# Keys, values and queries of layers 1 to 3 leave PSUM by ScalarE alone, in whole banks

## The chip, the cores and the metric

One Trainium2 chip. The kernel runs on all 8 cores, each with 2 of the 16 batch items and its own copy of the weights, and no core talks to another. The metric is the device time of one execution in microseconds, that of the slowest core; lower is better.

## The reference

Four attention layers follow each other, each adding to the residual `x` of 16 x 256 x 256 floats. Layer 0 normalises `x` (RMS) and attends with 16 heads of 16 columns to 77 context vectors of 512 columns, with 4 key and value heads. Layers 1 to 3 have one form, with 16 heads of 64:

```python
q = hidden_states @ Wq              # 256 -> 1024
k = encoder_hidden_states @ Wk      # 512 -> 1024
v = encoder_hidden_states @ Wv      # 512 -> 1024
logits = jnp.einsum('bhqd,bhkd->bhqk', q, k) * scale
logits = logits + col_bias[None, None, :, :]
probs = jax.nn.softmax(logits, axis=-1)
out = jnp.einsum('bhqk,bhkd->bhqd', probs, v)
out = out @ Wo + bo + residual
```

The last three lines stand shortened. The context is the same in all layers, so keys and values of layer l+1 can be computed while layer l still runs; queries need the residual of the layer before.

## The kernel before, in words

Each layer is 8 steps on a core: 2 batch items, 2 halves of the heads, 2 tiles of 128 queries. A step computes scores (TensorE, `score`, L541 and L546; L537 in layer 0), the row maximum and the difference (VectorE, `shift`, L820 and L825), the exponent (ScalarE, L728 or L730), the sum and its reciprocal (VectorE, `totals`, L832 and L834) and the product (GpSimd, L952 or L960). Two steps later TensorE transposes the probabilities (`turn0` L576, `turn` L559, `rest` L566). In layer 0 they are then multiplied with the values (`heads0`, L587) and projected (L620). In layers 1 to 3 values times output weights are formed first (`u_jobs` L487, `u_rest_job` L501), and `attend` (L607) multiplies the turned probabilities with that, in three products of high and low parts, so both `u` and `pT` leave PSUM as a high part by ScalarE (L698) and a low part by VectorE (L802). `result` (L841, L843) adds to the residual, and ScalarE and GpSimd split it again (L734, L980).

Keys and values (`kv_job`, L458) and queries (`q_job`, L471) of layers 1 to 3 are computed in couples: one job fills one PSUM bank with two blocks of 154 columns (keys, values) or 256 columns (queries). There are 4 jobs of keys, 4 of values and 8 of queries in each of the three layers: 48 in all. Each job leaves in halves. ScalarE waits for `filled` and copies the first half (`first_keys` L694, `first_values` L687 with two small copies L690, `first_half` L710). VectorE waits for `hi_done` of the same job, that is, until ScalarE is through, and copies the second (`second_keys` L796, `second_values` L789 with two copies L792, `second_half` L812).

The order of everything is one hand-written list, `program_order` (L70) with `last_steps` (L159). Every engine walks through it and takes its own part, so it is also the order of each engine's queue. In layer 0 the eight steps carry the 4 key jobs of layer 1 and three of the 4 value jobs as fill, and TensorE's scores come ahead of the transposes. The last fill of a step stands behind that step's exponent and sum. The second halves of the keys thus stand in VectorE's queue between the reciprocal of one step and the maximum of the next.

All jobs in `JOBS` (L179) share the three banks of `work` in turn. A job may begin when the job three places before it has been emptied (`begin`, `emptied`, L407 to L419): for a job in `SECOND` that is VectorE's counter `lo_done`, for one in `SCALAR_ALONE` (L181) ScalarE's `hi_done`. Both counters count through the list in order. The scores of a head group wait in the same way for their keys and queries (L525), `u_jobs` and `u_rest_job` for their values (L479, L497).

Weights for the next layer are loaded by SyncE, and each layer's query weights are split into a high part (ScalarE, `wq_hi_part`, L718, two halves) and a low part (GpSimd, L975). In the list these splits (`wq`) stand behind the key or query jobs of their step. VectorE also builds the mask tables of the next layer in steps 4 and 5 (`keys_named` L888, `keys_suppressed` L898).

Of the kernel before, what the change touches and what calls it, by code (L numbers as in the profile page):

```python
# [23 lines left out]
ALU = mybir.AluOpType  # L24
# [155 lines left out]
JOB = {step: n for n, step in enumerate(s for s in ORDER if s[1] in JOBS)}  # L180
SCALAR_ALONE = ("v0", "turn0", "pv0")  # L181
SECOND = {step: n for n, step in enumerate(s for s in JOB if s[1] not in SCALAR_ALONE)}
# [8 lines left out]
def build(nc, keys_in, scaled_in, queries_in, values_in, wkv, wq, wo, masks, tokens, out_dram):  # L191
    with ExitStack() as ctx:
# [213 lines left out]
        def _(pe):  # L406
# [69 lines left out]
            def u_jobs(l, b, m):  # L476

                out = [begin((l, "u", (b, m, swapped))) for swapped in range(2)]
                pe.wait_ge(lo_done, SECOND[l, "v", 2 * m + 1] + 1)  # L479
                if b == 0 and m == 0:  # L480
                    pe.wait_ge(wo_in, 16 * l)
                for i in range(2):
                    for swapped in range(2):
                        j = m * HP + 2 * i + swapped
                        for s in range(2):
                            rows, at = slice(s * HD, (s + 1) * HD), slot_of(s, swapped) * MAIN
                            last = nc.tensor.matmul(out[swapped][at:at + MAIN, i * C:(i + 1) * C],  # L487
                                                    vt[rows, j, b * SK:b * SK + MAIN], wo_sb[rows, j, :],
                                                    start=True, stop=True)
                        if i == 1:  # L490
                            last.then_inc(filled, 1)

            def u_rest_job(l, b):
                out = begin((l, "u_rest", b))
                if b == 0:
                    pe.wait_ge(wo_in, 16 * l)
                    pe.wait_ge(lo_done, SECOND[l, "v", COUPLES - 1] + 1)  # L497
                for m in range(2):
# [15 lines left out]
            def score(l, k):  # L514
# [8 lines left out]
                elif k % QT == 0:  # L523

                    pe.wait_ge(lo_done, max(SECOND[l, "q", (b, 2 * m + 1)], SECOND[l, "k", 2 * m + 1]) + 1)  # L525
                if n == 1:
# [134 lines left out]
        def _(act):  # L661
# [19 lines left out]

            def first_values(l, i):

                if (l, i) == (1, 0):
                    act.wait_ge(zeroed, 2)
                ps = couple(l, "v", i)
                nc.scalar.copy(vt[:, 2 * i, :], bank((l, "v", i))[:, 0:KEYS])  # L687
                for t in range(2):
                    at = slot_of(0, t) * REST
                    last = nc.scalar.copy(vr[0:HD, 2 * i + t, :, at:at + REST], ps[0:HD, t, :, MAIN:SK])  # L690
                last.then_inc(hi_done, 1)

            def first_keys(l, i):
                nc.scalar.mul(kt[l % 2][:, 2 * i, :], bank((l, "k", i))[:, 0:KEYS], SCALE).then_inc(hi_done, 1)  # L694

# [4 lines left out]
            def first_half(l, kind, i):  # L700

                ps = bank((l, kind, i))
                if kind == "k0":
                    act.wait_ge(lo_done, SECOND[0, "k0", 0] + 1)
                    ins = nc.scalar.mul(k0_sb, pair_of(ps[:, 0:2 * KEYS])[:, :, SK:KEYS], SCALE0)
                elif kind == "q0":
                    ins = nc.scalar.copy(q0_sb[:, i, 0:SQ], ps[:, 0:SQ])
                else:
                    b, i = i
                    ins = nc.scalar.copy(q_sb[:, 2 * i, tokens_of(b)], ps[:, 0:SQ])  # L710
                ins.then_inc(hi_done, 1)
# [40 lines left out]
            for l, kind, i in ORDER:  # L752
                if kind in JOBS:
                    act.wait_ge(filled, JOB[l, kind, i] + 1)
                    if kind == "k":
                        first_keys(l, i)
                    elif kind == "v":
                        first_values(l, i)
                    elif kind in ("k0", "q0", "q"):
                        first_half(l, kind, i)  # L760
# [16 lines left out]
        def _(dve):  # L777
# [5 lines left out]

            def second_values(l, i):

                if (l, i) == (1, 0):
                    dve.wait_ge(zeroed, 2)
                ps = couple(l, "v", i)
                nc.vector.tensor_copy(vt[:, 2 * i + 1, :], bank((l, "v", i))[:, KEYS:2 * KEYS])  # L789
                for t in range(2):  # L790
                    at = slot_of(1, t) * REST
                    last = nc.vector.tensor_copy(vr[HD:P, 2 * i + t, :, at:at + REST], ps[HD:P, t, :, MAIN:SK])  # L792
                last.then_inc(lo_done, 1)

            def second_keys(l, i):
                nc.vector.tensor_scalar(kt[l % 2][:, 2 * i + 1, :], bank((l, "k", i))[:, KEYS:2 * KEYS], SCALE, None,  # L796
                                        ALU.mult).then_inc(lo_done, 1)

            def lo_part(l, kind, i):
# [4 lines left out]
            def second_half(l, kind, i):  # L804

                ps = bank((l, kind, i))[:, SQ:2 * SQ]
                if kind == "q0":
                    dst = q0_sb[:, i, SQ:2 * SQ]
                else:
                    b, i = i  # L810
                    dst = q_sb[:, 2 * i + 1, tokens_of(b)]
                nc.vector.tensor_copy(dst, ps).then_inc(lo_done, 1)  # L812

# [90 lines left out]
            for l, kind, i in ORDER:  # L904
# [5 lines left out]
                elif (l, kind, i) in SECOND:  # L910
                    if (kind, i) == ("q0", 0):
                        squares()
                    dve.wait_ge(hi_done, JOB[l, kind, i] + 1)
                    if kind == "k":
                        second_keys(l, i)
                    elif kind == "v":
                        second_values(l, i)
                    elif kind in ("q0", "q"):
                        second_half(l, kind, i)
# [184 lines left out]
```

## Time and profile before

| | |
|---|---|
| times of the runs shown | median 240.66 us, 240.45 to 256.72, 3 runs |
| the profiled execution: its own time | 239.22 us |
| its span, slowest core (core 2) | 237.5 us |
| spans of the 8 cores | 236.3 to 237.5 us |
| mean granted TensorE clock of the cores | 0.991 to 1.000 |
| instructions on core 2 | 6110 |

The own time is what the metric counts. The span runs from the first to the last instruction of the core, and the views of the trace are measured from its start. Engines are PE (TensorE matmul), PEld (its weight load), DVE (VectorE), ACT (ScalarE) and POOL (GpSimd). A matmul's end is modelled, so the start of the next one tells more about TensorE's pace than the end shown.

### The profile page before, as it was taken

Reading aid. Unit: us, or ns where it says so; the run is one execution under the profiler, and the core shown is the slowest. Engines: PE = TensorE matmul, PEld = TensorE weight load, DVE = VectorE, ACT = ScalarE, POOL = GpSimd, SP = SyncE. Lnnn points to the kernel's source line nnn. Section 1 sums busy time; section 2 is a strip of 40 time slices with the busy share of each in tenths; the row PEclk is TensorE's granted clock in tenths of the full one; section 3 lists DMA queues with packets and bytes.
Section 4 is the critical chain, followed back from the end, with each engine's and each line's share of the span. In section 5 each row is a group of like instructions: output and inputs, shape, how many; then the busy total and the mean of one; then the engine's idle time right before and its main releaser. Section 6 shows DMA issues by size and latency. Waiting matters only on the chain.

```text
span 237.5 us, 6110 instructions; the slowest of 8 cores (236.3 to 237.5 us)
## 1 busy us (share of the span) xinstructions
PE 222.6 (94%) x2592; PEld 192.2 (81%) x2592; DVE 157.8 (66%) x310; ACT 96.5 (41%) x212; POOL 75.2 (32%) x124
## 2 busy tenths in 40 slices
PE   7899997999799999899999999999999989999794
PEld 6577785798479889699899688996998979886594
DVE  0379898545676657885475766677655869569951
ACT  2424864335533336432442532446224334336340
POOL 6342563321234024821202332353402222122220
PEclk9999999999979999999999999999999999999999
DMA  6990446507300400013247600050314000000101
GB/s 167 271 335 36 179 127 229 179 0 217 141 3 0 179 3 0 3 29 150 58 149 262 244 3 0 3 179 0 110 70 161 18 3 3 1 3 3 44 0 47
DMA packets 3819, 21.44 MB, mean 90 GB/s; under 512 B 452, under 2 KB 976, under 8 KB 1488
## 3 DMA queue, kind: packets, MB, share of 16 engines
q1 hardware_dynamic: 3744, 21.03, 26.5%
q8 instruction: 21, 0.34, 0.6%
q14 instruction: 6, 0.05, 0.1%
q10 hardware_dynamic: 48, 0.01, 0.0%
HBM read 20.52 MB, written 0.52 MB: 89 GB/s over the span
## 4 chain that ended last, share of the span: by engine, by line
PE 68%; DVE 20%; ACT 4%; DMA 3%; issue 2%; POOL 1%; SPq 0%; DVEq 0%; ACTq 0%
PE work L458 17%; PE out_ps L607 17%; PE work L471 15%; PE work L487 4%; PE scores L546 4%; DVE ex L825 3%; DVE top L820 3%; DVE total L832 3%; DVE u_lo L802 3%; DMA x<-queries_in 3%; PE work L559 2%; PE out_ps L620 2%; DVE pT_lo L802 2%; PE scores L541 2%; DVE x L843 2%
## 5 line engine op out<-in xcount | busy, mean ns | idle before, releaser
L960 POOL TENSOR_TENSOR probs<-ex,recip 128x512 f32<-128x512 f32 x24 | 25.5, 1062 | 106.2 <-DVE recip L834 106.2
L458 PE MATMUL work<-k_words,wkv_sb 128*128 128x154 f32 x384 | 55.0, 297 | 0.9 <-DVE u_lo L802 0.5
L458 PEld LDWEIGHTS work<-k_words,wkv_sb 128*128 128x128 f32 x384 | 51.1, 189 | 3.6 <-DVE u_lo L802 0.9
L607 PE MATMUL out_ps<-pT_hi,u_hi 128*128 128x256 f32 x120 | 35.2, 293 | 0.0
L607 PE MATMUL out_ps<-pT_lo,u_hi 128*128 128x256 f32 x120 | 33.9, 282 | 0.0
L607 PE MATMUL out_ps<-pT_hi,u_lo 128*128 128x256 f32 x120 | 33.8, 282 | 0.0
L832 DVE TENSOR_REDUCE total<-ex 128x8 f32<-128x616 f32 x32 | 25.4, 794 | 12.1 <-ACT ex L730 9.2
L730 ACT ACTIVATE ex<-ex 128x616 f32<-128x616 f32 x24 | 17.2, 718 | 29.8 <-DVE ex L825 29.8
L471 PE MATMUL work<-x_hi,wq_hi 128*128 128x256 f32 x96 | 28.5, 296 | 0.6 <-ACT vr L690 0.6
L825 DVE TENSOR_TENSOR ex<-scores,top 128x616 f32<-128x616 f32 x32 | 25.6, 800 | 3.1
L802 DVE TENSOR_TENSOR u_lo<-work,u_hi 128x512 fp32r<-128x512 f32 x30 | 19.3, 679 | 12.3 <-ACT u_hi L698 12.3
L471 PE MATMUL work<-x_lo,wq_hi 128*128 128x256 f32 x96 | 27.1, 282 | 0.0
L471 PE MATMUL work<-x_hi,wq_lo 128*128 128x256 f32 x96 | 27.1, 282 | 0.0
L820 DVE TENSOR_REDUCE top<-scores 128x8 f32<-128x616 f32 x32 | 25.3, 791 | 2.2 <-PE scores L546 1.5
L802 DVE TENSOR_TENSOR pT_lo<-work,pT_hi 128x512 fp32r<-128x512 f32 (+1 forms) x36 | 20.4, 597 | 6.2 <-ACT pT_hi L698 6.1
L607 PEld LDWEIGHTS out_ps<-pT_hi,u_hi 128*128 128x128 f32 x120 | 22.9, 191 | 1.6 <-issue 0.8
L698 ACT CAST u_hi<-work 128x512 fp32r<-128x512 f32 x30 | 16.2, 587 | 16.9 <-PE work L487 16.2
L607 PEld LDWEIGHTS out_ps<-pT_lo,u_hi 128*128 128x128 f32 x120 | 22.9, 191 | 0.0
L607 PEld LDWEIGHTS out_ps<-pT_hi,u_lo 128*128 128x128 f32 x120 | 22.9, 191 | 0.0
L698 ACT CAST pT_hi<-work 128x512 fp32r<-128x512 f32 (+1 forms) x36 | 17.4, 518 | 8.7 <-PE work L559 8.1
L471 PEld LDWEIGHTS work<-x_hi,wq_hi 128*128 128x128 f32 x96 | 18.2, 190 | 3.0 <-issue 2.0
L812 DVE COPY q_sb<-work 128x256 f32<-128x256 f32 x26 | 10.8, 415 | 13.8 <-ACT q_sb L710 12.6
(101 smaller groups left out, 341.6 us busy)
## 6 DMA issues: line engine op xcount, KB each, us to landing
wkv_sb<-wkv SPq DMA_DIRECT2D x12, 1024.0 KB, 6.2
wq_sb<-wq SPq DMA_DIRECT2D x3, 1024.0 KB, 10.6
wo_sb<-wo SPq DMA_DIRECT2D x3, 1024.0 KB, 6.1
x<-queries_in SPq DMA_DIRECT2D x1, 512.0 KB, 6.5
out<-x SPq DMA_DIRECT2D x4, 128.0 KB, 1.8
k_words<-keys_in SPq DMA_DIRECT2D x1, 436.0 KB, 4.6
v_words<-values_in SPq DMA_DIRECT2D x1, 387.0 KB, 8.0
scaled_words<-scaled_in SPq DMA_DIRECT2D x1, 257.0 KB, 5.3
```

What stands on the lines that cost most here:

```text
L458: last = nc.tensor.matmul(out[:, j * KEYS:(j + 1) * KEYS], wkv_sb[n % 2][:, e, at:at + P], ctx_sb[:, e, :], start=(e == 0), stop=(e == ET ...
L471: last = nc.tensor.matmul(out[:, t * SQ:(t + 1) * SQ], wp[:, c, j * P:(j + 1) * P], xp[:, c, tokens_of(b)], start=(c == 0 and n == 0), sto ...
L487: last = nc.tensor.matmul(out[swapped][at:at + MAIN, i * C:(i + 1) * C], vt[rows, j, b * SK:b * SK + MAIN], wo_sb[rows, j, :], start=True, ...
L607: last = nc.tensor.matmul(out_ps[:, c, :], up[:, b, m * HT + t, cs], pp[s % 2][:, t, :], start=(m == 0 and c == 0 and t == 0 and i == 0), ...
L698: nc.scalar.copy(dst, src).then_inc(hi_done, 1)
L730: nc.scalar.activation(e, e, ACT.Exp).then_inc(exped, 1)
L802: nc.vector.tensor_tensor(dst, src, hi.bitcast(F32), ALU.subtract).then_inc(lo_done, 1)
L812: nc.vector.tensor_copy(dst, ps).then_inc(lo_done, 1)
L820: nc.vector.tensor_reduce(t, s, AX.X, ALU.max).then_inc(maxed, 1)
L825: nc.vector.tensor_tensor(ex[n % 3][:].rearrange("p (a h n) -> p a h n", a=2, n=SK), s, t.unsqueeze(3).to_broadcast((P, 2, HH // 2, SK)), ...
L832: nc.vector.tensor_reduce(total[n % 2][:], heads(ex[n % 3][:]), AX.X, ALU.add).then_inc(totalled, 1)
L960: nc.gpsimd.tensor_tensor(main, e[:, :, :, 0:MAIN], r.unsqueeze(3).to_broadcast((P, HP, 2, MAIN)), ALU.mult)
```

## The change

The three kinds of job join `SCALAR_ALONE`, and with that leave `SECOND`. ScalarE copies the whole bank: keys in one instruction of 308 columns, queries in one of 512, values in one of 308 and four small ones in place of two. VectorE's three functions for them go (the halves of layer 0's own queries, L808, stay), and every wait on `lo_done` for these jobs becomes one on `hi_done`. The order of the list, the banks, the matmuls and the transfers are as before.

```diff
--- before.py
+++ after.py
@@ -178,7 +178,7 @@
 ORDER = program_order()
 JOBS = ("q0", "k0", "v0", "turn0", "pv0", "q", "k", "v", "u", "u_rest", "turn", "rest")
 JOB = {step: n for n, step in enumerate(s for s in ORDER if s[1] in JOBS)}
-SCALAR_ALONE = ("v0", "turn0", "pv0")
+SCALAR_ALONE = ("v0", "turn0", "pv0", "k", "v", "q")
 SECOND = {step: n for n, step in enumerate(s for s in JOB if s[1] not in SCALAR_ALONE)}
 BY_JOB = list(JOB)
 
@@ -476,7 +476,7 @@
             def u_jobs(l, b, m):
 
                 out = [begin((l, "u", (b, m, swapped))) for swapped in range(2)]
-                pe.wait_ge(lo_done, SECOND[l, "v", 2 * m + 1] + 1)
+                pe.wait_ge(hi_done, JOB[l, "v", 2 * m + 1] + 1)
                 if b == 0 and m == 0:
                     pe.wait_ge(wo_in, 16 * l)
                 for i in range(2):
@@ -494,7 +494,7 @@
                 out = begin((l, "u_rest", b))
                 if b == 0:
                     pe.wait_ge(wo_in, 16 * l)
-                    pe.wait_ge(lo_done, SECOND[l, "v", COUPLES - 1] + 1)
+                    pe.wait_ge(hi_done, JOB[l, "v", COUPLES - 1] + 1)
                 for m in range(2):
                     for t in range(HP):
                         j = m * HP + t
@@ -522,7 +522,7 @@
                         pe.wait_ge(k0_spread, m + 1)
                 elif k % QT == 0:
 
-                    pe.wait_ge(lo_done, max(SECOND[l, "q", (b, 2 * m + 1)], SECOND[l, "k", 2 * m + 1]) + 1)
+                    pe.wait_ge(hi_done, max(JOB[l, "q", (b, 2 * m + 1)], JOB[l, "k", 2 * m + 1]) + 1)
                 if n == 1:
                     pe.wait_ge(ms_done, 1)
                 if n >= 2:
@@ -679,19 +679,27 @@
                     act.wait_ge(attended, b)
                 nc.scalar.copy(o0[:, m, :], bank((0, "pv0", s))[:, 0:SQ]).then_inc(hi_done, 1)
 
-            def first_values(l, i):
+            def values(l, i):
 
                 if (l, i) == (1, 0):
                     act.wait_ge(zeroed, 2)
                 ps = couple(l, "v", i)
-                nc.scalar.copy(vt[:, 2 * i, :], bank((l, "v", i))[:, 0:KEYS])
-                for t in range(2):
-                    at = slot_of(0, t) * REST
-                    last = nc.scalar.copy(vr[0:HD, 2 * i + t, :, at:at + REST], ps[0:HD, t, :, MAIN:SK])
+                nc.scalar.copy(vt[:, 2 * i:2 * i + 2, :].rearrange("p j n -> p (j n)"),
+                               bank((l, "v", i))[:, 0:2 * KEYS])
+                for s in range(2):
+                    rows = slice(s * HD, (s + 1) * HD)
+                    for t in range(2):
+                        at = slot_of(s, t) * REST
+                        last = nc.scalar.copy(vr[rows, 2 * i + t, :, at:at + REST], ps[rows, t, :, MAIN:SK])
                 last.then_inc(hi_done, 1)
 
-            def first_keys(l, i):
-                nc.scalar.mul(kt[l % 2][:, 2 * i, :], bank((l, "k", i))[:, 0:KEYS], SCALE).then_inc(hi_done, 1)
+            def keys(l, i):
+                nc.scalar.mul(kt[l % 2][:, 2 * i:2 * i + 2, :].rearrange("p j n -> p (j n)"),
+                              bank((l, "k", i))[:, 0:2 * KEYS], SCALE).then_inc(hi_done, 1)
+
+            def queries(l, b, i):
+                nc.scalar.copy(q_sb[:, 2 * i:2 * i + 2, tokens_of(b)], pair_of(bank((l, "q", (b, i))))
+                               ).then_inc(hi_done, 1)
 
             def hi_part(l, kind, i):
                 dst, src = parts(l, kind, i, pT_hi, u_hi, x_hi)
@@ -703,11 +711,8 @@
                 if kind == "k0":
                     act.wait_ge(lo_done, SECOND[0, "k0", 0] + 1)
                     ins = nc.scalar.mul(k0_sb, pair_of(ps[:, 0:2 * KEYS])[:, :, SK:KEYS], SCALE0)
-                elif kind == "q0":
+                else:
                     ins = nc.scalar.copy(q0_sb[:, i, 0:SQ], ps[:, 0:SQ])
-                else:
-                    b, i = i
-                    ins = nc.scalar.copy(q_sb[:, 2 * i, tokens_of(b)], ps[:, 0:SQ])
                 ins.then_inc(hi_done, 1)
 
             def wq_hi_part(l, c):
@@ -753,10 +758,12 @@
                 if kind in JOBS:
                     act.wait_ge(filled, JOB[l, kind, i] + 1)
                     if kind == "k":
-                        first_keys(l, i)
+                        keys(l, i)
                     elif kind == "v":
-                        first_values(l, i)
-                    elif kind in ("k0", "q0", "q"):
+                        values(l, i)
+                    elif kind == "q":
+                        queries(l, *i)
+                    elif kind in ("k0", "q0"):
                         first_half(l, kind, i)
                     elif kind == "v0":
                         values0()
@@ -781,21 +788,6 @@
                 dst, src, mask = on_blocks(src, 0, m)
                 return nc.vector.scalar_tensor_tensor(dst, src, SCALE0, mask, ALU.mult, ALU.mult)
 
-            def second_values(l, i):
-
-                if (l, i) == (1, 0):
-                    dve.wait_ge(zeroed, 2)
-                ps = couple(l, "v", i)
-                nc.vector.tensor_copy(vt[:, 2 * i + 1, :], bank((l, "v", i))[:, KEYS:2 * KEYS])
-                for t in range(2):
-                    at = slot_of(1, t) * REST
-                    last = nc.vector.tensor_copy(vr[HD:P, 2 * i + t, :, at:at + REST], ps[HD:P, t, :, MAIN:SK])
-                last.then_inc(lo_done, 1)
-
-            def second_keys(l, i):
-                nc.vector.tensor_scalar(kt[l % 2][:, 2 * i + 1, :], bank((l, "k", i))[:, KEYS:2 * KEYS], SCALE, None,
-                                        ALU.mult).then_inc(lo_done, 1)
-
             def lo_part(l, kind, i):
                 dst, src = parts(l, kind, i, pT_lo, u_lo, x_lo)
                 hi, _ = parts(l, kind, i, pT_hi, u_hi, x_hi)
@@ -804,12 +796,7 @@
             def second_half(l, kind, i):
 
                 ps = bank((l, kind, i))[:, SQ:2 * SQ]
-                if kind == "q0":
-                    dst = q0_sb[:, i, SQ:2 * SQ]
-                else:
-                    b, i = i
-                    dst = q_sb[:, 2 * i + 1, tokens_of(b)]
-                nc.vector.tensor_copy(dst, ps).then_inc(lo_done, 1)
+                nc.vector.tensor_copy(q0_sb[:, i, SQ:2 * SQ], ps).then_inc(lo_done, 1)
 
             def shift(l, k):
 
@@ -911,11 +898,7 @@
                     if (kind, i) == ("q0", 0):
                         squares()
                     dve.wait_ge(hi_done, JOB[l, kind, i] + 1)
-                    if kind == "k":
-                        second_keys(l, i)
-                    elif kind == "v":
-                        second_values(l, i)
-                    elif kind in ("q0", "q"):
+                    if kind == "q0":
                         second_half(l, kind, i)
                         if (kind, i) == ("q0", 0):
                             mean_squares()
```

## Rows read from the trace of the kernel before

All rows are of core 2, the slowest.

**Rows 1.** The page, busy time, share of the span and instructions of each engine

```profile
PE 222.6 (94%) x2592; PEld 192.2 (81%) x2592; DVE 157.8 (66%) x310; ACT 96.5 (41%) x212; POOL 75.2 (32%) x124
```

**Rows 2.** Waits of TensorE: us in total, times, longest us

```profile
PE work L487 <- DVE pT_lo L802: 3.1, 2, 1.7
...
PE scores L541 <- DVE q_sb L812: 1.2, 3, 0.5
PE work L587 <- DVE vr L792: 1.2, 1, 1.2
```

**Rows 3.** Windows: stretch, its us, busy PE PEld DVE ACT POOL, PEclk, DMA share, GB/s

```profile
16.00:40.00 24.00, 22.34 (x174) 17.42 (x174) 22.24 (x42) 13.39 (x26) 11.65 (x8) 1.00 0.48 167
60.00:80.00 20.00, 18.04 (x246) 14.68 (x242) 13.26 (x25) 8.09 (x18) 5.95 (x11) 0.91 0.18 65
```

**Rows 4.** Timeline in layer 0, two key jobs' banks: start us, us, instruction, idle before it

```profile
18.62 1.10 PE L576 MATMUL work<-ident,probs 128*77 128x128 f32 x8
...
19.71 0.27 DVE L796 TENSOR_SCALAR kt<-work 128x154 f32<-128x154 f32 x1
...
19.89 0.79 DVE L820 TENSOR_REDUCE top<-scores 128x8 f32<-128x616 f32 x1
20.03 2.37 PE L458 MATMUL work<-k_words,wkv_sb 128*128 128x154 f32 x16 [0.32 <-DVE kt L796]
...
23.05 1.10 PE L576 MATMUL work<-ident,probs 128*77 128x128 f32 x8
...
23.98 2.27 PE L458 MATMUL work<-k_words,wkv_sb 128*128 128x154 f32 x16
...
31.94 1.10 PE L576 MATMUL work<-ident,probs 128*77 128x128 f32 x8
...
32.85 0.27 DVE L796 TENSOR_SCALAR kt<-work 128x154 f32<-128x154 f32 x1
...
33.17 2.37 PE L458 MATMUL work<-k_words,wkv_sb 128*128 128x154 f32 x16
```

**Rows 5.** Timeline in layer 0, the bank of the first value job

```profile
35.58 0.29 ACT L687 COPY vt<-work 128x154 f32<-128x154 f32 x1
...
36.19 1.10 PE L576 MATMUL work<-ident,probs 128*77 128x128 f32 x8
...
37.87 0.28 DVE L789 COPY vt<-work 128x154 f32<-128x154 f32 x1
...
38.48 0.80 DVE L820 TENSOR_REDUCE top<-scores 128x8 f32<-128x616 f32 x1
38.50 1.07 PE L587 MATMUL work<-pT,v_pad 77*32 77x256 f32 x16 [1.22 <-DVE vr L792]
```

**Rows 6.** Groups of ScalarE by shape: busy us, mean ns | idle us before, releasers

```profile
L698 ACT CAST u_hi<-work 128x512 fp32r<-128x512 f32 x30 | 16.2, 587 | 16.9 <-PE work L487 16.2 <-PE work L501 0.7
...
L710 ACT COPY q_sb<-work 128x256 f32<-128x256 f32 x24 | 9.0, 373 | 20.8 <-PE work L471 20.7
...
L687 ACT COPY vt<-work 128x154 f32<-128x154 f32 x12 | 3.5, 288 | 17.3 <-PE work L458 17.3
L690 ACT COPY vr<-work 64x26 f32<-64x26 f32 x24 | 3.0, 178 | 0.0
```

**Rows 7.** Timeline in layer 1, queries to the scores that need them

```profile
78.87 0.37 ACT L710 COPY q_sb<-work 128x256 f32<-128x256 f32 x1 [1.07 <-PE work L471]
...
79.27 0.42 DVE L812 COPY q_sb<-work 128x256 f32<-128x256 f32 x1 [1.01 <-ACT q_sb L710]
...
79.75 0.33 PE L541 MATMUL scores<-key_is,penalty 64*64 64x308 bf16 x4 [0.48 <-DVE q_sb L812]
```

**Rows 8.** Timeline in layer 1, queries ahead of the split of the weights

```profile
88.54 0.37 ACT L710 COPY q_sb<-work 128x256 f32<-128x256 f32 x1 [1.11 <-PE work L471]
...
88.81 1.05 ACT L718 CAST wq_hi<-wq_sb 128x1024 fp32r<-128x1024 f32 x1
...
99.94 0.66 PE L559 MATMUL work<-ident,probs 128*128 128x128 f32 x4 [0.66 <-DVE u_lo L802]
```

## The prediction

> **What bounds the kernel now.** I read the page first, and there the busy times of the engines [rows 1]: TensorE works for 94% of the span and ScalarE for 41%, so the change moves work onto an engine with room, and can win only what TensorE now loses in waiting. The page says how much, not where. The second view is the waits, those of TensorE alone [rows 2]. Its largest wait, 3.1 us in two places, is for the low parts of turned probabilities behind a chain of maximum, exponent and sum; no key, value or query stands in that chain and the change doesn't touch it. Two entries are the change's own: 1.2 us in three places in which scores wait for VectorE's half of the queries, and 1.2 us in one place in which layer 0's product with the values waits for VectorE's small copies of the values.
>
> The third view is the windows [rows 3]. From 16 to 40 us, the end of layer 0's eight steps, VectorE is busy 22.24 of 24.00 us, as much as TensorE with 22.34. This is the only stretch where VectorE is full; in the layers behind it both second halves and everything else have room. So I looked at layer 0 in the timeline, for places where a bank was held only because VectorE came late to it [rows 4, 5].
>
> **The change part by part.**
>
> First the price of a whole bank on ScalarE. The trace has no such copy of queries, but it has casts of the same 512 columns out of the same banks at 587 ns, and halves of 256 at 373 ns [rows 6]: 0.84 ns for each further column. A whole bank of queries is thus about 0.59 us, and one of 308 columns about 0.42 us, against 0.29 us for 154. From both sides: not below one half (0.37 us, 0.29 us), since the whole holds it, and not above two halves (0.75 us, 0.58 us). I take 0.59 and 0.42, by the row of the same size. What counts for the next instruction in the queue is less than the duration, since they overlap: behind a half of 256 the next starts 0.27 us after it [rows 8], where the half's own duration is 0.37. So a whole bank holds ScalarE's queue for about 0.22 us longer than a half. A values job has a 308-column copy and four small ones; with 178 ns each and the overlap the two small ones now add some 0.25, so four add 0.5 and the whole is about 0.87 us from start to end (0.29 at least, 2 x 0.29 + 4 x 0.18 = 1.29 us at most).
>
> The halves of now don't run side by side, though they are on two engines: VectorE's starts after ScalarE's is done. In layer 1 the half on ScalarE begins at 78.87, VectorE's at 79.27, it ends at 79.69, and the scores begin at 79.75 [rows 7], 0.88 us after the first copy. With one copy of 0.59 us and the same 0.06 us behind it they begin 0.65 us after it: 0.23 us saved where scores wait for them. With the dearest copy, 0.75 us, it would be 0.07.
>
> Here the Trainium skill speaks against the change, in Perfetto Trace Analysis, Optimizing Scalar/DVE Operations: where ScalarE and VectorE aren't full but leave bubbles on other engines, smaller instructions may let work finish sooner. By that the two halves should release the scores first; the row shows the opposite here, since the second waits for the first, and the gain would turn to a loss only if the halves overlapped.
>
> The skill's ScalarE: Activation LUTs, Rules for kernel authors, also wants plain multiplications and additions on VectorE, as faster per element. Its budget for a tight path, about 0.3 us and 0.83 ns an element, would make 512 columns an estimated 0.72 us; the measured cast of that size, 0.59 us, decides, and by the page's estimate the saving above would be 0.10 us.
>
> Now layer 0. When a second half of the keys is behind the reciprocal in VectorE's queue, the bank is free only after it. The first key job: TensorE's transposes start at 18.62, and the next key job, which needs that bank, at 20.03, right after VectorE's copy of 19.71 to 19.98. Without a wait the next group starts 0.93 us after such transposes begin, as at 23.05 and 23.98 [rows 4]. That makes 19.55, so 0.48 us are lost. The idle column says 0.32, as the modelled end of the matmuls hides the rest. The fourth key job: transposes at 31.94, VectorE's copy from 32.85 to 33.12, the next job at 33.17 instead of 32.87: 0.30 us. The first value job: ScalarE takes its half at 35.58, but VectorE is in its mask table and the sum of the step and takes the other only at 37.87; L587 starts at 38.50 instead of 36.19 + 0.93 = 37.12 [rows 5]: 1.38 us. With ScalarE alone the values would be out 0.87 us after 35.58, at 36.45, before 37.12, and even the dear 1.29 us gives 36.87. Sum 2.16 us.
>
> Would VectorE then be the next one late? Its own queue gets shorter too. A key's half moves the next maximum by 19.89 - 19.71 = 0.18 us [rows 4], four times, and the value's three copies by 38.48 - 37.87 = 0.61 us [rows 5]: 1.33 us. TensorE gains 2.16, that is 0.83 more. The maximum of the step behind starts at 38.48, while its scores had been there for 2 us (TensorE made them before the transposes of 36.19), and the next scores need only the difference of two steps before. I take it that this lead covers the 0.83 us, and keep 1.33 as the lower end. It isn't below that, because nothing is added to VectorE; the upper end is 2.16 and a small rest from the other banks, 2.4.
>
> Of the three waits of scores for queries I count two at 0.23 us, together 0.46. The third is in the last layer, where the next thing needed is the turned probabilities, which stand behind the same copies in ScalarE's queue: what scores win there the product behind them doesn't, so 0 (between -0.1 and 0.24).
>
> What ScalarE gets is charged where someone waits for it. In layer 1 the second copy of queries at 88.54 has the split of the weights (1.05 us) right behind it [rows 8], and behind that come the turned probabilities, VectorE's low parts, maximum, exponent and sum up to TensorE's wait of 0.66 us at 99.94. There the 0.22 us arrive in full. The same pair in layer 2 has no wait of TensorE for that chain at its end: it hides under `attend` and key matmuls. Elsewhere the longer copies stand ahead of exponents and high parts whose users are steps away: a value job delays the following instruction of ScalarE by 0.39 us, and TensorE uses what comes of it one or two steps, 4 us or more, later. I cost these at nothing; if that cover were gone, 12 value jobs would cost 0.39 us each (the second rival).
>
> The removed waits, semaphores and VectorE instructions outside layer 0 are worth nothing by themselves, as VectorE has 30% free there. SyncE's loads hang on `filled`, TensorE's own progress, and start earlier with it; no queue gets a new transfer, and no transfer's wait is among TensorE's behind layer 0.
>
> Sum: -2.16 - 0.46 + 0.22 = -2.40 us. The profiled execution would go from 239.22 to 236.8 us, its span from 237.5 to 235.1. The runs shown have their median 1.44 us above that execution, so the forecast is 240.66 - 2.40 = 238.3 us, 1.0% less.
>
> **The rivals.**
>
> *VectorE gives back the lead* (chance 0.17). For: it is full up to 40 us, and maximum, difference, exponent and sum are a chain which the change shortens by 1.33 us only. Against: that chain has a step of slack to TensorE. If it binds, and if ScalarE's whole copies cost their upper bound (0.07 instead of 0.23 in two places), the sum is -1.33 - 0.14 + 0.3 = -1.2: 239.5 us, and with a little more lost, up to 240.2.
>
> *ScalarE becomes the late engine* (chance 0.09), the case on the other side. Place: the value jobs, in all layers, where five instructions stand ahead of an exponent or a high part. It decides from the point where what TensorE needs of that exponent comes less than 0.39 us before it is used. Then 12 x 0.39 = 4.7 us are added, and with the 2.4 won: 242.9 us, slower by 0.9%. For: the chain from 88.54 to 99.94 shows that TensorE does wait at the end of a queue of ScalarE. Against: ScalarE idles before most of these copies.
>
> *The clock* (chance 0.09). Between 60 and 80 us the granted clock is 0.91 [rows 3]: before it fell TensorE stood idle in the first of its two waits for turned probabilities [rows 2], and behind that it ran at the lower of its two levels, 1.2 GHz, for a while. A clock at full speed in those 20 us is worth at most 0.09 x 20 = 1.8 us. The change doesn't take that wait away, but the cores' mean clocks differ, 0.991 to 1.000, so the dip isn't on all of them and can go or come; all cores without one, and layer 0's gain in full, gives 237.0 us. A dip more on the slowest core gives 239.5 to 240.
>
> *The change doesn't do what it says* isn't likely: banks are told free by the same list that decides who empties them, so once a kind is ScalarE's alone, TensorE no longer waits for VectorE.
>
> **How the numbers follow.** Forecast 238.3 us with chance 0.65, its own range 237.6 to 239.3. Range for 8 in 10: from 237.0, the clock's good case, to 240.4, which takes in VectorE's case and leaves out ScalarE's and small drifts. A measurement of this kernel can tell about 2% from no change, 4.8 us. No case gives so much faster except a saving that I have not seen: 0.04. Slower by over 2% needs ScalarE late and a clock that falls too: 0.03. Within 2%: 0.93.
>
> **What would show it.** In the profile of the changed kernel: the three waits of TensorE in layer 0 on VectorE's keys and values are gone, and L587's second group starts near 36.3 instead of 38.50; scores in layers 1 and 2 wait some 0.25 us on ScalarE instead of 0.48 on VectorE; the wait at the end of layer 1 is near 0.9 instead of 0.66 us; VectorE's busy time is down by some 20 us and ScalarE's up by about 12; the waits of 3.1 us stay as they are. I would be wrong if TensorE waited for exponents or high parts in new places, if VectorE were TensorE's releaser from 36 to 48 us, or if the copies of 512 columns took much over 0.6 us.

## The result, and the profile after

The changed kernel takes 237.76, 237.73 and 237.46 us, where the kernel before took 240.66 and 240.45 (executions in which some cores were disturbed and slower, as the 256.72 us shown above and one of 254.49 us of the changed kernel, are left out of all comparisons): a ratio of 0.988 (0.985 to 0.991), 1.2% or 2.9 us less. The forecast was 238.3 us. The prediction called everything within 2% "no change"; the interval lies wholly below 1, so this is a change, and that bound was too coarse.

The busy line on the page of the changed kernel:

```profile
PE 220.6 (93%) x2592; PEld 191.1 (81%) x2592; DVE 137.6 (58%) x238; ACT 107.2 (45%) x236; POOL 75.1 (32%) x124
```

VectorE has gone from 157.8 to 137.6 us and from 310 to 238 instructions, ScalarE from 96.5 to 107.2 us [rows 1]. TensorE's work is the same. TensorE's waits (us in total, times, longest):

```profile
PE work L487 <- DVE pT_lo L794: 3.1, 2, 1.7
PE work L426 <- DMA x<-queries_in: 2.8, 1, 2.8
PE work L559 <- DVE u_lo L794: 1.7, 3, 0.9
PE work L566 <- DVE u_lo L794: 1.3, 2, 0.8
...
PE scores L541 <- ACT q_sb L701: 0.5, 2, 0.2
PE work L501 <- DVE pT_lo L794: 0.4, 1, 0.4
```

The two entries which were the change's own [rows 2] are gone: no wait for the small copies of values, and the scores now wait for ScalarE, 0.24 us in two places, not 0.5. The 3.1 us for turned probabilities stand as they were. L559 has grown from 1.5 to 1.7 us, and L501, in the last layer, has come in with 0.4. L566 is no growth: it has 1.3 us on core 3 of the kernel before too, which like this core keeps its clock throughout. The 2.8 us before L426 are the arrival of `x` on this core, and have nothing to do with the change: the first query matmul starts at 10.38 us here and at 8.36 on the core shown before. So spans of cores are no good ruler for effects of some tenths. Below, positions are counted from the start of the first L426 on the same core, and ends (of the last matmul) are taken from a core at a mean clock of 0.997 or more. On that ruler the cores of one kernel agree within 0.1 us. A core with a dip of the granted clock, as core 2 of the kernel before (0.54 and 0.60 of full speed in the two stretches from 66 to 70 us, near the lower level of 1.2 GHz, behind 1.48 us in which TensorE waited), ends 1.0 us later than the others, at 226.0 instead of 225.0.

| us from L426 | second L587 | first L471 | last L487 | last matmul ends |
|---|---|---|---|---|
| before | 30.1 | 39.7 | 215.4 | 225.0 |
| changed | 27.9 | 37.4 | 212.9 | 222.5 |

All but some 0.2 of the 2.5 us are won before the first query of layer 1. Layer 0 in the timeline of the changed kernel, the stretches of [rows 4] and [rows 5]:

```profile
20.64 1.10 PE L576 MATMUL work<-ident,probs 128*77 128x128 f32 x8
...
21.58 2.27 PE L458 MATMUL work<-k_words,wkv_sb 128*128 128x154 f32 x16
...
37.10 0.52 ACT L693 COPY vr<-work 64x26 f32<-64x26 f32 x4
...
37.24 1.10 PE L576 MATMUL work<-ident,probs 128*77 128x128 f32 x8
...
38.27 1.07 PE L587 MATMUL work<-pT,v_pad 77*32 77x256 f32 x16
```

The key job at 21.58 starts 0.94 us behind the transposes, where it had started 1.41 behind, and L587 starts 1.03 behind them, where it had been 2.31. ScalarE's four small copies of the values begin at 37.10 and end at 37.62, 0.65 us before L587 starts. The copies by form:

```profile
L701 ACT COPY q_sb<-work 128x512 f32<-128x512 f32 x24 | 14.1, 587 | 16.7 <-PE work L471 16.5
...
L697 ACT ACTIVATE kt<-work 128x308 f32<-128x308 f32 x12 | 5.1, 425 | 14.2 <-PE work L458 14.2
L687 ACT COPY vt<-work 128x308 f32<-128x308 f32 x12 | 5.0, 413 | 14.2 <-PE work L458 14.2
```

587 ns for a whole bank of queries, 425 and 413 for 308 columns: the sizes that the prediction took. The hand-over to the scores [rows 7], and ScalarE's queue through the split of the weights [rows 8]:

```profile
77.70 0.59 ACT L701 COPY q_sb<-work 128x512 f32<-128x512 f32 x1 [0.85 <-PE work L471]
...
78.33 0.33 PE L541 MATMUL scores<-key_is,penalty 64*64 64x308 bf16 x4 [0.24 <-ACT q_sb L701]
```

```profile
87.13 0.59 ACT L701 COPY q_sb<-work 128x512 f32<-128x512 f32 x1 [0.90 <-PE work L471]
...
87.61 1.05 ACT L723 CAST wq_hi<-wq_sb 128x1024 fp32r<-128x1024 f32 x1
...
98.75 0.66 PE L559 MATMUL work<-ident,probs 128*128 128x128 f32 x4 [0.87 <-DVE u_lo L794]
```

The scores start 0.63 us after the copy began (0.88 before); the split starts 0.48 us behind the copy (0.27 before), and the wait at the end of layer 1 is 0.87 us (0.66 before).

### The profile page after: what moved, and what is told of

It reads as the page before. It is cut to its first block, busy times and chain, and to the rows that moved or that the text cites. A ratio compares the mean times of both kernels' runs of the same rounds, so it can differ in the third digit from the quotient of the medians.

```text
span 236.0 us, 6061 instructions; the slowest of 8 cores (234.4 to 236.0 us)
## 1 busy us (share of the span) xinstructions
PE 220.6 (93%) x2592; PEld 191.1 (81%) x2592; DVE 137.6 (58%) x238; ACT 107.2 (45%) x236; POOL 75.1 (32%) x124
## 4 chain that ended last, share of the span: by engine, by line
PE 63%; DVE 22%; ACT 5%; DMA 4%; issue 3%; POOL 2%; SPq 0%; DVEq 0%; POOLq 0%; ACTq 0%
PE out_ps L607 17%; PE work L471 15%; PE work L458 15%; PE work L487 4%; DVE ex L812 4%; DVE total L819 4%; PE scores L546 4%; DMA x<-queries_in 4%; DVE top L807 4%; DVE u_lo L794 3%; PE work L559 2%; DVE pT_lo L794 2%; PE scores L541 2%; DVE x L830 2%; ACT ex L733 1%
## 5 line engine op out<-in xcount | busy, mean ns | idle before, releaser
L458 PE MATMUL work<-k_words,wkv_sb 128*128 128x154 f32 x384 | 54.8, 297 | 0.5 <-DVE u_lo L794 0.3
L458 PEld LDWEIGHTS work<-k_words,wkv_sb 128*128 128x128 f32 x384 | 51.2, 189 | 2.7 <-DVE u_lo L794 0.9
L471 PE MATMUL work<-x_hi,wq_hi 128*128 128x256 f32 x96 | 28.4, 296 | 0.6 <-POOL x_lo L963 0.6
L471 PE MATMUL work<-x_lo,wq_hi 128*128 128x256 f32 x96 | 27.1, 282 | 0.0
L471 PE MATMUL work<-x_hi,wq_lo 128*128 128x256 f32 x96 | 27.1, 282 | 0.0
L701 ACT COPY q_sb<-work 128x512 f32<-128x512 f32 x24 | 14.1, 587 | 16.7 <-PE work L471 16.5
L471 PEld LDWEIGHTS work<-x_hi,wq_hi 128*128 128x128 f32 x96 | 18.2, 190 | 3.0 <-issue 2.7
```

The costliest lines, as they stand in the source:

```text
L458: last = nc.tensor.matmul(out[:, j * KEYS:(j + 1) * KEYS], wkv_sb[n % 2][:, e, at:at + P], ctx_sb[:, e, :], start=(e == 0), stop=(e == ET ...
L471: last = nc.tensor.matmul(out[:, t * SQ:(t + 1) * SQ], wp[:, c, j * P:(j + 1) * P], xp[:, c, tokens_of(b)], start=(c == 0 and n == 0), sto ...
L701: nc.scalar.copy(q_sb[:, 2 * i:2 * i + 2, tokens_of(b)], pair_of(bank((l, "q", (b, i))))).then_inc(hi_done, 1)
```

## The experiments

Every ratio is to the kernel before, run on the same chip, with its 95% interval. Positions are on the ruler above. Where only a kind or some steps are whole, `SECOND` is built by a function of the step, and the waits ask `SECOND` which counter to use; of these edits only the deciding line is shown.

**Keys and values alone.** Queries stay in halves:

```diff
+def alone(step):
+    l, kind, i = step
+    return kind in SCALAR_ALONE or kind in ("k", "v")
...
+SECOND = {step: n for n, step in enumerate(s for s in JOB if not alone(s))}
```

> Keys and values of layers 1 to 3 leave by ScalarE alone, queries in halves by both engines as before. Counted from the start of L426 on the same core, the first query matmul of layer 1 (L471) stands at 39.66 us in the kernel before and 37.40 in the changed one. My theory (the gain is made in layer 0, by banks of keys and values that come free earlier): 37.4 here too, the waits of scores for queries back at 0.48 us on VectorE, the wait of L559 at the end of layer 1 back at 0.66, and a ratio to before near 0.990. Rival (the gain is spread over all layers, by VectorE being relieved of 10 us of query copies): the ratio stays well above 0.990, near 0.995.

Measured: ratio 0.991 (0.988 to 0.993), L471 at 37.4 us, last matmul at 222.8. Two waits of TensorE (L574 is L559 of the other kernels, L556 is L541):

```profile
PE work L574 <- DVE u_lo L843: 1.5, 3, 0.7
PE scores L556 <- DVE q_sb L853: 1.2, 3, 0.5
```

Both waits are back where they were, and the gain of layer 0 is whole. What the queries bring in all three layers, on top of that, is the rest, 0.3 us.

**Queries alone.** The other way round.

> Queries of layers 1 to 3 leave by ScalarE alone, keys and values in halves as before. Theory: L471 stays at 39.66 us behind L426, the two waits of scores for queries fall from 0.48 to 0.24 us, the wait of L559 at the end of layer 1 rises from 0.66 to 0.87, so about 0.3 us less in all, a ratio of 0.999 that no timing tells from 1. Rival (queries carry half of the gain or more, as half of VectorE's relief is theirs): 0.994.

Measured: ratio 1.000 (0.998 to 1.002), L471 at 39.7, last matmul at 224.9 where 224.7 was expected. Waits of one core at full clock (L602 is L587, L473 is L458):

```profile
PE work L574 <- DVE u_lo L843: 1.7, 3, 0.9
...
PE work L602 <- DVE vr L833: 1.2, 1, 1.2
...
PE work L473 <- DVE kt L837: 0.3, 1, 0.3
```

Layer 0 keeps its waits for banks of values and keys, and alone the queries bring 0.1 us. The rival, that VectorE's relief of some 10 us in the layers behind is worth something by itself, falls: those 10 us had no user.

**Halves, but both on ScalarE.** The merging goes, the hand-over stays away:

```diff
-                nc.scalar.copy(q_sb[:, 2 * i:2 * i + 2, tokens_of(b)], pair_of(bank((l, "q", (b, i))))
-                               ).then_inc(hi_done, 1)
+                for t in range(2):
+                    last = nc.scalar.copy(q_sb[:, 2 * i + t, tokens_of(b)],
+                                          bank((l, "q", (b, i)))[:, t * SQ:(t + 1) * SQ])
+                last.then_inc(hi_done, 1)
```

Keys and values are split in the same way.

> As the changed kernel, but ScalarE takes each bank in two instructions, one for each half, so what goes is the hand-over to VectorE and what stays away is the merging. From the starts of neighbouring copies (0.27 us behind one of 256 columns, 0.18 behind one of 154) two halves end 0.64 us after the first starts, against 0.59 for the whole. Theory (the hand-over to VectorE's queue is what cost): scores wait 0.29 us for queries, 0.05 more than with whole banks, L471 at 37.4 us behind L426, ratio near 0.988. Rival (whole banks are what wins, by the fixed cost of an instruction): ScalarE is 24 x 0.16 + 24 x 0.17 = 8 us busier, scores wait 0.4 us or more, and half of the gain is gone, ratio 0.994.

Measured: ratio 0.990 (0.987 to 0.994), L471 at 37.4, last matmul at 222.8. The wait of the scores, and ScalarE's copies of queries:

```profile
PE scores L541 <- ACT q_sb L704: 0.6, 2, 0.3
```

```profile
77.21 0.65 ACT L704 COPY q_sb<-work 128x256 f32<-128x256 f32 x2 [0.79 <-PE work L471]
...
77.91 0.33 PE L541 MATMUL scores<-key_is,penalty 64*64 64x308 bf16 x4 [0.30 <-ACT q_sb L704]
```

```profile
L704 ACT COPY q_sb<-work 128x256 f32<-128x256 f32 x48 | 15.5, 376 | 15.6 <-PE work L471 15.4
```

48 copies of 376 ns, and still the scores wait only 0.3 us; they start 0.70 us after the first copy began. So nearly all of the gain comes from taking the second half out of VectorE's queue; whole banks bring 0.3 of the 2.5 us.

**VectorE kept as busy as before.** At the places of layer 1's keys and values VectorE waits as it did, and works on a tile of its own (the lines that make the tile are left out):

```diff
+                elif kind in ("k", "v") and l == 1:
+                    dve.wait_ge(hi_done, JOB[l, kind, i] + 1)
+                    at = 3 * (i + COUPLES * (kind == "v"))
+                    for n, width in enumerate((KEYS, 2 * REST, 2 * REST)[:1 if kind == "k" else 3]):
+                        nc.vector.tensor_reduce(spare_top[:, at + n:at + n + 1], spare[:, 0:width], AX.X, ALU.max)
                 elif kind == "scores":
```

> As the changed kernel, but at each place where VectorE took a half of layer 1's keys and values it still waits for ScalarE and then works as long on a tile of its own (a maximum over 154 columns, and for values two more over 26), which nobody waits for. The banks come free as in the changed kernel, the relief of VectorE's queue in layer 0 is taken back. Theory as in the prediction (the lead of TensorE covers VectorE, the gain is the banks' release alone): L587's second group stays at 27.9 us and L471 at 37.4 us behind L426. Rival (VectorE's shorter queue is needed too, since the residual of layer 0 stands in that queue behind the values of the last step): L587's second group at 27.9 too, but L828 starts only when VectorE is through with that work, 34.6 us behind L426 in place of 33.0, and L471 stands near 39.0; layer 0's gain falls from 2.26 to some 0.6 us.

Measured: ratio 0.989 (0.987 to 0.992), L587 at 28.0, L471 at 37.5, last matmul at 222.7 us. Its timeline (L426 starts at 9.90, L831 is the addition to the residual, L474 the first query matmul):

```profile
43.28 0.43 DVE L916 TENSOR_REDUCE spare_top<-spare 128x1 f32<-128x154 f32 x3
...
43.63 0.75 DVE L831 TENSOR_TENSOR x<-out_ps,x 128x256 f32<-128x256 f32 x2
...
47.40 0.36 PE L474 MATMUL work<-x_hi,wq_hi 128*128 128x256 f32 x1 [0.57 <-POOL x_lo L973]
```

The three idle instructions push the residual to 33.73 us behind L426, 0.7 us later than in the changed kernel, and that moves L474 by 0.1. The gain of layer 0 is the release of banks: with most of VectorE's queue given back, 2.16 of 2.26 us remain. Each of layer 0's key jobs holds it for 0.18 us again, as before, a value job for 0.35 us in place of 0.61. My rival had that queue end at 34.6, 0.9 too late.

**Keys alone, and values alone.** One kind each by ScalarE alone, one execution each; the positions are the result, not the times.

> Keys alone by ScalarE, values and queries in halves as before. Positions are counted from the start of L426 on a core at full clock. Theory (each gain is one bank that comes free earlier; where the value bank still waits for VectorE, what counts is how much shorter VectorE's queue is): the key jobs' waits go, but the second group of the product with the values still waits for VectorE's half of the values, which comes 4 x 0.18 = 0.72 us earlier: it stands at 29.4 us (before 30.14, changed kernel 27.89), and L471 at 38.9 to 39.0 (before 39.66, changed 37.40). Rival (the banks of keys carry their own 0.98 us): L471 at 38.7.

> Values alone by ScalarE, keys and queries in halves as before. Theory: the two waits for the banks of keys stay as before, the wait for the bank of the first values goes whole, so L587's second group stands at 28.86 us behind L426 (before 30.14) and L471 at 38.4 (before 39.66). Rival (with VectorE's queue as long as before through the key halves, the values' release is not enough): above 29.5 and 39.0.

Measured, keys alone: L587 at 29.7, L471 at 39.2 us. Measured, values alone: L587 at 28.8, L471 at 38.4 us. One wait of TensorE in each:

```profile
PE work L602 <- DVE vr L833: 1.8, 1, 1.8
```

```profile
PE work L473 <- DVE kt L837: 0.3, 1, 0.3
```

Values alone came out as the theory said. Keys alone didn't: with the two waits for banks of keys gone TensorE arrives earlier at the values' bank and then waits 1.8 us for it, since VectorE's queue had become shorter by 0.42 us and not by 0.72. Neither number of mine was right, and the reason stood in the timeline of the changed kernel, in layer 0 and in layer 1:

```profile
30.08 2.36 POOL L958 TENSOR_TENSOR wq_lo<-wq_sb,wq_hi 128x1024 fp32r<-128x1024 f32 x1
30.31 2.46 DVE L875 TENSOR_TENSOR is_token<-keyno,tokf 128x308 f32<-128x308 f32 x1
```

```profile
81.02 0.47 DVE L875 TENSOR_TENSOR is_token<-keyno,tokf 128x308 f32<-128x308 f32 x1
```

The same VectorE instruction takes 2.46 us beside GpSimd's low part of the weights and 0.47 without it. It starts 0.23 us behind GpSimd's and ends 0.33 behind it. GpSimd starts when VectorE's reciprocal lets it; what VectorE gains between that and its mask instruction it spends waiting for GpSimd. In the kernel before the two were 0.46 us apart, and the instruction took 2.24:

```profile
28.52 2.36 POOL L975 TENSOR_TENSOR wq_lo<-wq_sb,wq_hi 128x1024 fp32r<-128x1024 f32 x1
...
28.98 2.24 DVE L888 TENSOR_TENSOR is_token<-keyno,tokf 128x308 f32<-128x308 f32 x1
...
34.19 2.36 POOL L975 TENSOR_TENSOR wq_lo<-wq_sb,wq_hi 128x1024 fp32r<-128x1024 f32 x1
...
34.64 2.24 DVE L898 TENSOR_TENSOR key_is<-is_either 128x308 bf16<-128x308 f32 x1
34.76 0.81 ACT L728 ACTIVATE ex<-ex,rms 128x616 f32<-128x616 f32 x1 [1.05 <-DVE ex L825]
...
36.92 0.80 DVE L832 TENSOR_REDUCE total<-ex 128x8 f32<-128x616 f32 x1
```

**The split moved, nothing else changed.** The kernel before, with its halves:

```diff
-                ([], some(1, "k", 2) + some(1, "wq", 0)),
-                ([], some(1, "k", 3) + some(1, "wq", 1)),
-                ([], some(1, "v", 0)),
-                ([], some(1, "v", 1)),
+                ([], some(1, "k", 2)),
+                ([], some(1, "k", 3)),
+                ([], some(1, "v", 0) + some(1, "wq", 0)),
+                ([], some(1, "v", 1) + some(1, "wq", 1)),
```

> The kernel before, with all halves as they were; only the two halves of the split of layer 1's query weights are moved from steps 3 and 4 of layer 0 to steps 5 and 6. In the runs so far VectorE's mask instructions of layer 0 (128x308, two inputs in SBUF) end 0.3 us behind GpSimd's low part of the split, at 2.24 or 2.46 us in place of 0.47. Theory (VectorE is full at the end of layer 0 because GpSimd's split holds it up, and the wait of 1.22 us for the values' bank is a result of that): is_token and key_is take 0.47 us each, the sum of step 5 is some 3 us earlier, L587's second group stands at 28.4 to 28.9 us behind L426 (before 30.14) and L471 at 38.0 to 38.6 (before 39.66), with the ratio near 0.995, without a half moved. Rival (the two overlap in time without one holding the other, and VectorE's instructions are as long by themselves there): durations of 2.24 us stay, L587 at 30.14, ratio 1.000.

Measured: ratio 0.993 (0.990 to 0.995), L587 at 28.5, L471 at 38.0, last matmul at 223.4 us. The timeline of one core:

```profile
30.47 0.47 DVE L888 TENSOR_TENSOR is_token<-keyno,tokf 128x308 f32<-128x308 f32 x1
...
35.18 0.47 DVE L898 TENSOR_TENSOR key_is<-is_either 128x308 bf16<-128x308 f32 x1
...
38.49 2.37 POOL L975 TENSOR_TENSOR wq_lo<-wq_sb,wq_hi 128x1024 fp32r<-128x1024 f32 x1
```

Both mask instructions take 0.47 us, and 1.6 of the change's 2.5 us are had without moving a half. In the kernel before, VectorE was full at the end of layer 0 because for twice 1.8 us it was held, not at work. The Trainium skill, SBUF — State Buffer, Who interferes with whom, says so: a VectorE instruction with two inputs in SBUF and a GpSimd instruction that reads SBUF exclude each other, and the later one waits for the whole of the other. The trace agrees (2.24 and 2.46 us beside GpSimd, 0.47 without).

The edit also takes the high part of the split (1.04 us) out of ScalarE's queue in these steps, which could be a rival cause. The rows of the kernel before speak against it: the exponent ended at 35.57 us, and the sum behind it started only at 36.92, when `key_is` was through at 36.88. The change together with this move in layer 0 was not run, so what the halves are still worth once VectorE is free isn't shown.

**Two couples of queries back in halves.** The changed kernel, but queries of couples 2 and 3 of the second item by both engines:

```diff
+    return kind in SCALAR_ALONE or kind in ("k", "v") or kind == "q" and i not in ((1, 2), (1, 3))
```

> The changed kernel, but the queries of couples 2 and 3 of the second item, of which the last stands ahead of the split of the next layer's weights in ScalarE's queue, leave in halves by both engines again. Theory: the wait of L559 at the end of layer 1 falls back from 0.87 to 0.66 us and the rest stays, so 0.2 us less than the changed kernel, with a start-to-end of 222.3 us behind L426 in place of 222.5. Rival (the longer wait there comes from the keys' whole bank, 0.42 us, in the same queue): the wait stays at 0.87, the end at 222.5.

Measured: ratio 0.989 (0.987 to 0.992), last matmul at 222.2 us. Its wait at the end of layer 1 (L574 is L559):

```profile
PE work L574 <- DVE u_lo L843: 1.5, 3, 0.7
```

The wait is back at 0.66, so the growth came from the whole bank of queries ahead of the split. The median, 237.03 us, looked 0.7 us better than that of the changed kernel, so both ran again on one chip.

> The changed kernel once more, beside the next one on the same chip: a ratio to before near 0.989, 222.5 us from the start of L426 to the last matmul on a core at full clock.

> The version with two couples of queries of the second item still in halves, beside the changed kernel on the same chip. Theory: 0.27 us less than that one, 222.23 us from L426 to the last matmul, a ratio to before 0.001 lower, which the timing can't tell apart. Rival (the difference of 0.7 us between the medians of the two so far is real): 0.003 lower.

Measured: the changed kernel 0.989 (0.986 to 0.992) and 222.5 us; the other 0.991 (0.988 to 0.993) and 222.2 us. The 0.3 us are there on the ruler and can't be seen in the times. The 0.7 us weren't the kernels': the kernel before differed by 0.8 us between the two comparisons (medians 240.6 and 239.8), and the ratios were 0.988 and 0.989.

**The split one step later in all layers.** On the changed kernel:

```diff
-            ([], u(l, 0, 1) + q(l, 1, 2, 3) + some(n, "wq", 0)),
-            (some(n, "k", 2), some(n, "wq", 1)) if l == 1 else (some(n, "k", 1), some(n, "k", 2) + some(n, "wq", 1)),
-            ([], u(l, 1, 0) + some(l, "u_rest", 1)),
+            ([], u(l, 0, 1) + q(l, 1, 2, 3)),
+            (some(n, "k", 2), some(n, "wq", 0)) if l == 1 else (some(n, "k", 1), some(n, "k", 2) + some(n, "wq", 0)),
+            ([], u(l, 1, 0) + some(n, "wq", 1) + some(l, "u_rest", 1)),
```

> The changed kernel, with the split of the next layer's query weights moved: the first half one step later, behind the exponent of step 5, the second behind the first two high parts of step 6. Theory (ScalarE's queue through the split sets the wait of L559 at the end of layer 1): the wait falls from 0.87 us to about 0.4, since the turned probabilities of step 3 no longer stand behind 1.05 us of split; the end at 222.1 us behind L426 in place of 222.5. Rival (the low part of the second half on GpSimd then comes too late for the first queries of the next layer): that wait is gone, but L471 waits as long or longer at the start of layers 2 and 3, and the end is at 222.5 or later.

Measured: ratio 0.992 (0.990 to 0.995), last matmul at 222.8 us. The wait of L559, and GpSimd at the end of layer 2 (L958 is the low part of the weights, L963 that of `x`):

```profile
PE work L559 <- DVE u_lo L794: 1.2, 3, 0.4
```

```profile
161.04 2.38 POOL L958 TENSOR_TENSOR wq_lo<-wq_sb,wq_hi 128x1024 fp32r<-128x1024 f32 x1 [0.52 <-ACT wq_hi L723]
...
163.36 1.30 POOL L963 TENSOR_TENSOR x_lo<-x,x_hi 128x512 fp32r<-128x512 f32 x1
```

The wait falls to 0.40 us in its place, and the rival is right about the end: GpSimd's low part of `x` stands behind that of the weights, and runs from 155.1 to 156.4 us behind L426, 0.9 us later than in the changed kernel. The first queries of layer 3 come 0.37 us later than in the changed kernel, 156.53 against 156.16; those of layer 2 come only 0.04 earlier, 92.41 against 92.45, though the wait ahead of them has lost 0.47.

## Why the prediction was right or wrong

*Time.* 238.3 us were forecast and 237.7 measured; on the ruler, -2.40 against -2.5. The ratio alone would give 2.9 us, and its interval holds 2.5; the second comparison gave 0.989, or 2.6 us.

*Two steps failed.* The first turned the sum into chances: "A measurement of this kernel can tell about 2% from no change". Its runs tell 0.3% either way, so a saving of 1.0% that was worked out should have stood as faster; the text gave 0.93 to "within 2%" and called nothing below that visible. The second is the step on VectorE's queue in layer 0: the prediction took VectorE for full of work there, and counted a queue shorter by 1.33 us as its lower end. The runs showed an engine that GpSimd held for 3.5 us, and a queue shorter by 0.42 to 0.47 us. The sum came near all the same, since it was made of the banks' waits as measured, whatever made VectorE late.

*Whole banks on ScalarE* (0.59 and 0.42 us) held, at 0.587 and 0.42; a value job's copies took 0.81 us from start to end, where 0.87 was taken. The budget of 0.3 us that the prediction quotes from the Trainium skill, ScalarE: Activation LUTs, Rules for kernel authors, is there that of an instruction with its bias as an operand, which a copy doesn't have; the measured 587 ns lie below its estimate of 0.72 us.

*The hand-over of queries* held: 0.24 us in two places, where 0.23 was counted. The third was put at nothing: in the last layer the last L487 but one is ahead of that of `kv_alone` by 0.53 us and the last by 0.28, against 0.32 before the hand-over, so what the scores won there was given back, with 0.04 more, at L501's new wait.

*Layer 0* was put at 0.48 + 0.30 + 1.38 = 2.16 us and came to 2.26. The last term was too large: L587 starts 1.03 us behind its transposes even without a wait, not 0.93, which is the pace of key jobs, and the term is 1.28. Two terms of 0.1 were missing: a key job that has waited lasts longer up to the next scores (20.03 to 22.33, 2.30 us) than one that hasn't (21.58 to 23.77, 2.19 us in the changed kernel). Two of the three waits are of that kind.

*VectorE's lead.* "I take it that this lead covers the 0.83 us" was right, and `vector_kept_busy` shows it: the release of the banks is enough. But the lower end of 1.33 us for VectorE's shorter queue was mis-sized: by the sum of step 5 the queue is 0.47 us earlier in the changed kernel, and 0.42 in `k_alone`. Of the 22.24 us in its window [rows 3], 3.5 were waiting for GpSimd, counted as busy; the changed kernel, relieved of the halves, still shows 21.41 us in the same stretch (18 to 42 us on core 3). So the prediction had nearly the right term for the wait of the values (1.38 for 1.28), and laid it to work in the queue; `before_split_moved` takes that wait away with all the work left in.

*ScalarE's price* of 0.22 us at the end of layer 1 was 0.21, and `q_two_halved` shows where it comes from. The covers elsewhere held: TensorE has no new wait behind value jobs.

*Smaller instructions.* What the Trainium skill says in Perfetto Trace Analysis, Optimizing Scalar/DVE Operations, that breaking up instructions may let work finish sooner, isn't borne out here. From the start of the first copy to the scores it is 0.63 us with one piece, 0.70 with two on ScalarE (`halves_on_scalar`) and 0.88 with the halves on two engines. Whether pieces that ran side by side would help wasn't tried.

*The clock* played no part in what the ruler shows, as only cores without a dip are compared there. A dip costs 1.0 us, where the prediction allowed at most 1.8, and cores with and without one are found in both kernels.

## What to carry to other kernels

A bank that two engines empty one after the other is released by the later of two queues. Ask at each place what stands ahead of the second half; where the second engine is late the price is that queue (up to 1.3 us for one bank here), and not the copy (0.3 to 0.4 us). And before an engine is relieved because a window shows it full, compare the mean of each of its instructions there with the same instruction elsewhere: a duration that is five times as long was a wait here, and its cause could be moved without touching a half.

## What the runs showed of the hardware that was not expected

VectorE's instruction with two inputs in SBUF (128x308) took 2.24 us when it started 0.46 us behind a GpSimd instruction of 2.36 us, 2.46 us when it started 0.23 behind, and 0.47 us when there was none. It appears as busy, not as idle, in every view. A wait of TensorE ahead of a key job cost some 0.1 us more than the late start: 2.30 against 2.19 us from the job's start to the next scores. Its first weight load then began with its first matmul, at 20.03 us; without a wait the load began 0.10 us ahead, at 23.88 for 23.98.
